# Mamba-like mixer with a gated expert block on one core: a write's low parts computed first, narrow products spread, the first step of the last stage reordered

**Profile.** How to read it: one execution, slowest core, us unless ns; L and a number is a source line. 1 busy time by engine, 2 the same in 40 slices (tenths; PEclk the granted TensorE clock), 3 DMA queues, 4 the chain that set the end, 5 groups by cost and what they waited for, 6 DMA issues and landing times.

```text
span 998.2 us, 15647 instructions
## 1 busy us (share of the span) xinstructions
PE 908.4 (91%) x4658; PEld 705.1 (71%) x4658; DVE 751.2 (75%) x2015; ACT 535.2 (54%) x1037; POOL 468.1 (47%) x533
## 2 busy tenths in 40 slices
PE   3999999998686887876999999999999999999997
PEld 3787888886454554544777877777777877787776
DVE  5776878575686778777777878787878787787875
ACT  2777677778898879885333333333323333333330
POOL 2164578887686778876543433144133441340000
PEclk8999999999688889788999999999999999999999
DMA  5236775546446344533520412214014131040001
GB/s 172 85 88 214 195 193 146 167 78 211 138 135 170 118 138 141 174 110 126 196 87 21 169 34 82 94 42 168 24 39 147 42 123 66 21 168 21 21 4 40
DMA packets 63690, 110.07 MB, mean 110 GB/s; under 512 B 18539, under 2 KB 44437, under 8 KB 60565
## 3 DMA queue, kind: packets, MB, share of 16 engines
q1 hardware_dynamic: 54388, 90.23, 28.2%
q0 software_dynamic: 7168, 18.03, 6.3%
q10 hardware_dynamic: 2080, 1.19, 0.6%
HBM read 61.51 MB, written 47.92 MB: 110 GB/s over the span
## 4 chain that ended last, share of the span: by engine, by line
PE 62%; DVE 11%; DMA 11%; ACT 5%; issue 5%; SPq 3%; POOL 2%; ACTq 0%; DVEq 0%; POOLq 0%
PE bank L1440 32%; PE bank L1163 6%; PE bank L1376 5%; DMA bc_scratch<-r 4%; PE bank L1349 4%; DMA bl<-bc_scratch 3%; SPq L459 2%; PE bank L1404 2%; PE bank L1300 2%; PE bank L1173 2%; PE bank L1191 2%; PE bank L1388 1%; DMA score_scratch<-score 1%; DMA res_gate_scratch<-rg 1%; PE bank L1227 1%
## 5 line engine op out<-in xcount | busy, mean ns | idle before, releaser
L798 POOL TENSOR_TENSOR ssm<-ssm,rg 128x512 f32<-128x512 f32 x30 | 35.2, 1194 | 256.0 <-DVE ssm L1927 256.0
L1440 PE MATMUL bank<-wexph,xhl 128*128 128x512 f32 x512 | 144.0, 403 | 0.0
L1440 PE MATMUL bank<-wexph,cr 128*128 128x512 f32 x512 | 143.1, 401 | 0.0
L786 POOL DMA_INDIRECT xtm<-y_scratch,idxu x112 | 110.2, 984 | 61.3 <-issue 30.3
L1440 PEld LDWEIGHTS bank<-wexph,xhl 128*128 128x128 f32 x512 | 93.2, 188 | 22.5 <-DVE xf L2033 1.7
L1440 PEld LDWEIGHTS bank<-wexph,cr 128*128 128x128 f32 x512 | 93.4, 188 | 21.9 <-DVE ysb L2033 1.7
L729 POOL TENSOR_TENSOR sm<-sm,rg 128x512 f32<-128x512 f32 x80 | 102.5, 1282 | 12.7 <-DVE rg L1853 7.0
L1853 DVE TENSOR_TENSOR rg<-rg,bank 128x512 f32<-128x512 f32 x112 | 72.4, 679 | 40.5 <-PE bank L1300 32.7
L973 ACT ACTIVATE rg<-dists,aown 128x512 f32<-128x512 f32 x128 | 82.0, 719 | 0.2
L1440 PE MATMUL bank<-wexpl,xhl 128*128 128x512 f32 x256 | 80.6, 396 | 0.0
L1440 PE MATMUL bank<-wexpl,cr 128*128 128x512 f32 x256 | 80.4, 395 | 0.0
(11 more groups left out here) (314 smaller groups left out, 2081.2 us busy)
## 6 DMA issues: line engine op xcount, KB each, us to landing
xin<-in_x SPq DMA_DIRECT2D x16, 1024.0 KB, 5.6
res_gate_scratch<-rg SPq DMA_DIRECT2D x16, 1024.0 KB, 10.6
rg<-res_gate_scratch SPq DMA_DIRECT2D x8, 2048.0 KB
y_scratch<-ysb SPq DMA_DIRECT2D x16, 512.0 KB, 3.6
out<-stage SPq DMA_DIRECT2D x16, 512.0 KB, 2.7
rows_scratch<-stage SPq DMA_DIRECT2D x8, 580.0 KB, 8.3
bc_scratch<-r SPq DMA_DIRECT2D x16, 288.0 KB, 3.4
rows_scratch<-xr SPq DMA_DIRECT2D x6, 580.0 KB, 8.3
```

What stands on the lines that cost most here:

```text
L786: pool.indirect_dma_start(out=xtm[:, t, h * P:(h + 1) * P], out_offset=None, in_=y_d[b // GB].rearrange("q p s c -> (q p s) c"), in_offset ...
L1440: last = pe.matmul(bank[4 + i][:, :], x_[:, k, i * P:(i + 1) * P], w[:, 2 * ep * KC + k:2 * ep * KC + k + KC + 1:KC, :], start=(n + k == 0 ...
```

**Old kernel.**

| stretch, us | what runs | PE busy | DVE busy | ACT busy | POOL busy | granted clock |
|---|---|---|---|---|---|---|
| 0 to 160 | first stage | 139.88 | 115.17 | 109.12 | 77.64 | 0.94 |
| 400 to 440 | chunks | 31.13 | 29.98 | 35.66 | 33.91 | 0.84 |
| 440 to 480 | last chunks, front of step 0 | 28.83 | 28.59 | 21.14 | 25.53 | 0.78 |
| 600 to 700 | steps of the third stage | 99.19 | 80.16 | 33.51 | 31.88 | 1.00 |

**Computes.**

```python
def conv(x):                                   # x: (8, 256, 32, 32), normalised over the channels
    xz = silu(einsum('oc,bchw->bohw', in_w, x) + in_b)
    x_ssm, res, gate = split(xz, 3, axis=1)    # 256 channels each
    xf = silu(depthwise_conv3(x_ssm) + dw_b)
    perm = argsort(score(mobius))              # one order of the 1024 tokens for each of 2 heads
    dbc = einsum('oc,bcn->bon', dbc_w, xf) + dbc_b          # dt, B (8), C (8) of each head
    dt, B, C = softplus(dbc[0]), dbc[1:9], dbc[9:17]
    x_h, dt, B, C = (gather(v, perm) for v in (xf, dt, B, C))
    # h_t = exp(dt A) h_{t-1} + dt B_t x_t ;  y_t = C_t h_t + D x_t
    y = gather(selective_scan(x_h, dt, -exp(A_log), B, C, D), argsort(perm))
    return silu(einsum('oc,bchw->bohw', out_w, y * silu(gate) + res) + out_b)

x = x + conv(ln(x))
t = tokens(x); n = ln(t)
w = softmax(n @ gate_w + gate_b); w = where(w >= 0.1, w, 0); w = w / sum(w)
t = t + sum_e w[:, e] * (n @ exp_w[e] + exp_b[e])           # 8 experts
```

**Patch.**

- VectorE, each chunk: rows_low of the next chunk (four subtractions) goes ahead of whole_kernel of the chunk before (two additions).
- VectorE, last chunk: low_z goes ahead of the second product with a decay, and the residual reads silu's result from PSUM (ScalarE leaves it there).
- TensorE, last chunk and after: out_proj of step 0 goes ahead of y_of of chunk 14; the last chunk's y_of is split, and its products with the states (y_states) go ahead of the transposes of normalised rows.
- ScalarE, last chunk: the copy of the columns comes after all decays.
- First stage, TensorE: dbc in two halves around the second half of in_proj's last block, and the next image's first in_proj block between and behind the transposes. GpSimd: the rest of softplus's front comes behind deviations.

```diff
--- before.py
+++ after.py
@@ -589,7 +589,7 @@
 
             TERMS = 7
 
-            def softplus_front(b):
+            def softplus_power(b):
 
                 own = Steps(pool, soft_front, b)
                 pool.wait_ge(neg_ready.sem, neg_ready.at(b, 2))
@@ -597,6 +597,10 @@
                 own.settle()
                 own.did(pool.tensor_scalar(sp[:, 2, :], sp[:, 1, :], 2.0, None, ALU.add))
                 own.settle()
+                return own
+
+            def softplus_ratio(own):
+
                 own.did(pool.tensor_tensor(sp[:, 2, :], sp[:, 2, :], minus[:, :], ALU.pow))
                 own.settle()
                 own.did(pool.tensor_tensor(sp[:, 2, :], sp[:, 2, :], sp[:, 1, :], ALU.mult))
@@ -669,9 +673,10 @@
                 if b == NB - 2:
                     scatter_order(1, 1)
                 if b:
-                    softplus_front(b - 1)
+                    front = softplus_power(b - 1)
                 deviations(b + 1)
                 if b:
+                    softplus_ratio(front)
                     softplus_back(b - 1)
                 if 1 <= b <= WEXP_PARTS:
                     low_experts(b - 1)
@@ -707,11 +712,11 @@
                 pool.wait_ge(xn1_full[k].sem, xn1_full[k].at(NB, 0))
             gather_rows(Chunk(0))
             gather_rows(Chunk(1))
-            softplus_front(NB - 2)
+            softplus_ratio(softplus_power(NB - 2))
             up_to_token(Chunk(0))
             softplus_back(NB - 2)
             up_to_token(Chunk(1))
-            softplus_front(NB - 1)
+            softplus_ratio(softplus_power(NB - 1))
             pool.wait_ge(rows_stored[0].sem, rows_stored[0].at(NB // 2, 0))
             gather_rows(Chunk(2))
             gather_rows(Chunk(3))
@@ -1027,6 +1032,12 @@
                     act.activation(tcm[:, m, :], bank[banks[m]][:, :], ACT.Silu,
                                    bias=outb[:, m:m + 1]).then_inc(m3_free[m].sem, 1)
 
+            def first_silu_t():
+                for m in range(KC):
+                    act.wait_ge(m3_full[m].sem, m3_full[m].at(0, 1))
+                    act.activation(bank[FRONT_BANKS[m]][:, :], bank[FRONT_BANKS[m]][:, :], ACT.Silu,
+                                   bias=outb[:, m:m + 1]).then_inc(m3_free[m].sem, 1)
+
             def copy_t(v, par, banks):
                 for f in range(2):
                     act.wait_ge(t_full[f].sem, t_full[f].at(v, 1))
@@ -1063,10 +1074,9 @@
                 for h in range(HEADS):
                     y_rows(Chunk(CHUNKS - 3), h)
                 z_high(0)
-                decays(last, 2, 5)
+                decays(last, 2, S)
                 columns(last)
-                decays(last, 5, S)
-                silu_t(0, FRONT_BANKS)
+                first_silu_t()
                 states_by_tile(last)
                 for h in range(HEADS):
                     y_rows(c, h)
@@ -1150,9 +1160,9 @@
                                             xtm[:, TPH * hf + i, k * P:(k + 1) * P], ident[:, :])
                     last.then_inc(xn1_full[k].sem, 1)
 
-            def in_proj(b, par, lo, hi):
+            def in_proj(b, par, lo, hi, halves=(0, 1)):
                 for m in range(lo, hi):
-                    for hf in range(2):
+                    for hf in halves:
                         cols = slice(hf * HALF, (hf + 1) * HALF)
                         if m == 0:
                             for k in range(KC):
@@ -1164,15 +1174,17 @@
                                                  start=(n + k == 0), stop=(n + k == 3))
                         last.then_inc(mm_full[hf].sem, 1)
 
-            def dbc_by_tokens(b):
-
-                pe.wait_ge(xf_ready.sem, xf_ready.at(b, KC))
-                pe.wait_ge(dbc_used.sem, dbc_used.at(b, 0))
-                for t in range(NT):
+            def dbc_by_tokens(b, lo=0, hi=NT):
+
+                if lo == 0:
+                    pe.wait_ge(xf_ready.sem, xf_ready.at(b, KC))
+                    pe.wait_ge(dbc_used.sem, dbc_used.at(b, 0))
+                for t in range(lo, hi):
                     for k in range(KC):
                         last = pe.matmul(bank[D_BANK][:, t * HEADS * R:(t + 1) * HEADS * R], xf[:, k, t * P:(t + 1) * P],
                                          wdbc[:, k, :], start=(k == 0), stop=(k == KC - 1))
-                last.then_inc(dbc_full.sem, 1)
+                if hi == NT:
+                    last.then_inc(dbc_full.sem, 1)
 
             def rows_by_tokens(b, lo, hi):
 
@@ -1251,15 +1263,21 @@
 
             def batch(b):
                 par, ahead = b % 2, b + 1 < NB
-                in_proj(b, par, 0, 1)
+                if b == 0:
+                    in_proj(b, par, 0, 1)
                 if ahead:
                     x_by_tokens(b + 1)
                 if ahead:
                     in_proj(b, par, 1, 5)
                     normalised_x(b + 1)
-                    in_proj(b, par, 5, MI)
-                    dbc_by_tokens(b)
-                    rows_by_tokens(b, 0, 4)
+                    in_proj(b, par, 5, MI, (0,))
+                    dbc_by_tokens(b, 0, TPH)
+                    in_proj(b, par, 5, MI, (1,))
+                    dbc_by_tokens(b, TPH, NT)
+                    rows_by_tokens(b, 0, 2)
+                    in_proj(b + 1, 1 - par, 0, 1, (0,))
+                    rows_by_tokens(b, 2, 4)
+                    in_proj(b + 1, 1 - par, 0, 1, (1,))
                 else:
                     in_proj(b, par, 1, 3)
                     pe.wait_ge(consts_ready, 1)
@@ -1300,18 +1318,27 @@
                     pe.matmul(bank[BC_BANK + s % 3][:, :], bl[c.two][:, s, :], cr[c.two][:, s, :], start=True,
                               stop=True).then_inc(bc_full[s % 3].sem, 1)
 
-            def y_of(c, i):
+            def y_states(c, i):
 
                 pe.wait_ge(hx_ready.sem, hx_ready.at(c.q, 1))
+                pe.wait_ge(y2_used[i].sem, y2_used[i].at(c.q, 0))
+                pe.matmul(bank[SY_BANK + i][:, :], cwt[c.four][:, :],
+                          hx[c.two][:, GB * i:GB * (i + 1), :].rearrange("p t c -> p (t c)"),
+                          start=True, stop=False, skip_group_check=True)
+
+            def y_kernel(c, i):
+
                 pe.wait_ge(k_ready.sem, k_ready.at(c.q, 2))
-                pe.wait_ge(y2_used[i].sem, y2_used[i].at(c.q, 0))
-                dst = bank[SY_BANK + i]
-                pe.matmul(dst[:, :], cwt[c.four][:, :], hx[c.two][:, GB * i:GB * (i + 1), :].rearrange("p t c -> p (t c)"),
-                          start=True, stop=False, skip_group_check=True)
                 for b in range(GB):
-                    last = pe.matmul(dst[:, b * P:(b + 1) * P], kbd[:, GB * i + b, :], xr[c.row][:, GB * i + b, 0:P],
+                    last = pe.matmul(bank[SY_BANK + i][:, b * P:(b + 1) * P], kbd[:, GB * i + b, :],
+                                     xr[c.row][:, GB * i + b, 0:P],
                                      start=False, stop=(b == GB - 1), skip_group_check=True)
                 last.then_inc(y2_full[i].sem, 1)
+
+            def y_of(c, i):
+
+                y_states(c, i)
+                y_kernel(c, i)
 
             def body(q):
                 c = Chunk(q)
@@ -1323,12 +1350,12 @@
                 products(c, 3, 4)
                 if q == CHUNKS - 2:
                     first_y_by_channels(0)
+                if q == CHUNKS - 1:
+                    out_proj(0, FRONT_BANKS)
                 if q:
                     y_of(Chunk(q - 1), 0)
                 else:
                     rows_by_tokens(NB - 1, 0, 1)
-                if q == CHUNKS - 1:
-                    out_proj(0, FRONT_BANKS)
                 products(c, 4, 6)
                 if q == CHUNKS - 2:
                     first_y_by_channels(1)
@@ -1480,13 +1507,15 @@
 
             chunks(body)
             t_by_tokens(0, FRONT_BANKS)
+            for h in range(HEADS):
+                y_states(Chunk(CHUNKS - 1), h)
             normalised_by_channels(0, xn0, FRONT_BANKS)
-            y_of(Chunk(CHUNKS - 1), 0)
+            y_kernel(Chunk(CHUNKS - 1), 0)
             logits(0, 0)
             pe.wait_ge(wexp_low, WEXP_PARTS)
             experts(0, 0, 0, 1)
             logits_by_tokens(0)
-            y_of(Chunk(CHUNKS - 1), 1)
+            y_kernel(Chunk(CHUNKS - 1), 1)
             experts(0, 0, 1, 2)
             for h in range(HEADS):
                 pe.wait_ge(y2_used[h].sem, y2_used[h].at(CHUNKS, 0))
@@ -1872,16 +1901,16 @@
             def body(q):
                 c = Chunk(q)
                 times_decay(c, 0)
+                if q + 1 < CHUNKS:
+                    rows_low(Chunk(q + 1))
                 if q:
                     whole_kernel(Chunk(q - 1))
-                if q + 1 < CHUNKS:
-                    rows_low(Chunk(q + 1))
+                if q == CHUNKS - 1:
+                    low_z(0)
                 if q + 1 < CHUNKS:
                     distances(Chunk(q + 1))
                 times_decay(c, 1)
                 times_decay(c, 2)
```

(12 more changed lines are left out.)

**Effect.** Change in run time: -1.5%.

The changed kernel takes 985.95 us (median of 4 runs, 977.22 to 988.88) against 997.57 us (4 runs), a ratio of 0.9851 with a 95% interval of 0.981 to 0.9893.

A forecast was written before the change was run, and what follows sets the result against it. TensorE was taken to bound the third stage and most of the first, and a ring through the store and read back the chunks. 996.9 - 8.5 (chunks) - 3 (step 0) - 0.5 (first stage) = 984.9, forecast 985 us, range 977 to 992.

The forecast's parts named there:

- step 0: After the chunks: y_states (1.71 + 1.05 us) moves into the wait for the norm, residual comes sooner; about 3 us off.
- the chunks' ring: Chunks: whole_kernel's 1.39 us leaves the loop through rows_low, store and read back; 18 us at most, 8.5 us off taken.
- 0.6 us net: Chunks: gain taken for each of 14, as ScalarE could give up only 1.4 us and some chunks hardly waited.
- The exchange of waits: Chunks: whole_kernel ends 0.74 us later, and the second product waits for it.
- the first stage at 0.5 us: First stage: the same products, spread, on a full engine; 0.5 us off.
- The other side: Chunks: VectorE waits for ScalarE's late high parts ahead of whole_kernel, each of 14 grows 0.74 us; 1004 us; slower 0.04.

**Why the forecast time was right, and one of its terms was not.**

- **The sum.** 985 us was forecast, 12.0 us off: 8.5 from the chunks, 3 from step 0, 0.5 from the first stage. Measured were 985.95 us, 11.6 us off. The terms of the chunks and of step 0 were about right. That the total is right as well is luck, since two errors cancel: the first stage gives ten times its term when changed alone, and about 5 us of the parts' sum are lost when all are together. Alone the parts gave 8.1 us (chunks), 4.9 us (TensorE's order in the first stage) and 4.0 us (step 0), 17 in all. These are differences of medians, and the four runs of the changed kernel alone lie between 977.2 and 988.9 us, so the 5 us are themselves known to some microseconds only.

- **The main cause is the chunks' ring.** A chunk's length is set by a ring: first product, first decay product, low parts of the next operands (rows_low), their store to DRAM and read back, next first product. The prediction took the 1.39 us of whole_kernel, which stood ahead of rows_low on VectorE, out of this ring, and took 0.6 us of it as net for each of 14 chunks (8.4 us, written as 8.5). With rows_low put ahead of whole_kernel alone the kernel took 988.8 us against 996.9, 8.1 us or 0.58 us a chunk. With that order alone undone in the changed kernel it took 993.2 us against 986.0. The traces agree. From the first to the last read back of bl the chunks took 198.1 to 201.5 us in the five kernels with the old order, 200.0 on the mean, and 190.7 to 194.2 us in the three with the new one and all gathers, 192.3 on the mean; 6 of these 7.7 us are idle time of TensorE. The ring can be split at two marks, the issue of the store and the issue of the last read back (mean of 15 chunks, us):

| trace | read back to next store | store to its read back | chunk |
|---|---|---|---|
| before | 6.56 | 6.65 | 13.21 |
| order swapped alone | 5.89 | 6.91 | 12.80 |
| whole change | 5.82 | 7.12 | 12.94 |
| whole change, GpSimd's old order | 6.13 | 6.59 | 12.71 |
| swapped, half of the gathers | 5.62 | 6.65 | 12.27 |

- **Where the rest of the 1.39 us went.** In 7 of the 15 chunks with the order swapped alone, and in 10 of 15 with the whole change, the first leg is 4.7 to 5.7 us, so it shrank by about the full 1.4 us; in the others it stayed at 6 to 8 us, and what held it there was not traced. On the mean it gave 0.4 to 0.7 us. Then in two of three traces the second leg gave 0.3 to 0.5 us back. In the chunk looked at, the store is now issued 0.7 us behind the gather of token rows, where it was 2.3 us behind it. From 300 to 430 us its median landing rose from 3.4 to 4.0 us with the order swapped alone and to 4.5 us with the whole change; with the swap and half of each gather left out it was 3.3 us. With GpSimd's old order in the whole change it was 3.4 us, and the second leg gave nothing back. So the slower store behind a gather is a part of the answer, and its share is not measured. The prediction did not have this term. Its 0.6 us net came from ScalarE, which is idle for 11% of a chunk and so could give up 1.4 us at most; no run tested that limit, and that the guess came out is luck too. The Trainium skill, "DMA: Bandwidth & Descriptors", section "Queues, rings and completion order", says that each DMA engine takes turns between the queues that have work for it; the store's later read back close behind a gather agrees with that, and the page has no price for it.

- **The exchange of waits was foreseen.** The prediction said that the second product would wait longer for kbd. PE's wait for bl fell from 29.3 to 15.9 us, its wait for kbd rose from 9.8 to 23.1 us; with the order swapped alone they were 15.1 and 21.2 us.

- **The failed term: the first stage at 0.5 us, "the same products, spread, on a full engine".** The prediction took a busy engine for one at its full rate. In the kernel before, 32 products of 34 columns and 16 transposes stand together; behind the narrow products the granted clock is 0.59, a mix of the two levels 1.2 and 2.4 GHz, and the transposes take between 3.1 and 3.5 us in six of the seven images. In the changed kernel they take 2.1 us in each, at clock 1.00 where it was looked at. TensorE's new order alone made the kernel 4.9 us faster, and dbc's split alone, with the transposes left in one piece, 4.0 us; with either the transposes took 2.1 us in every image seen. The number of slow images also goes with the length of the first stage where its order is the old one: with six, five, five and three of seven slow, the first read back of bl was issued at 249.8, 247.9, 245.6 and 243.2 us. PE was counted busy all through the slow stretch, so its busy share could not show this; the transposes' own durations did, and they stood in the timeline that the prediction was read from (3.46 us in one place). The Trainium skill, "TensorE: Matmul & The Clock Gate", section "Part 1: The HAM clock gate", says that the clock gate follows how busy TensorE has been recently. This trace agrees only if busy is not what the profile counts: it counts 3.90 of 3.90 us while the clock is on its way down.

- **Why the parts do not add up.** The change also puts deviations (a step of the next image's layer norm on GpSimd) ahead of softplus's second slow power, 2.9 us long. With it TensorE comes to the last image's first chunk sums 11.1 us after GpSimd has issued the first gather of token rows, and the rows are not in; with the old GpSimd order, in three traces with TensorE's or dbc's new order, it comes 13.8 to 14.1 us after, and they are. In the changed kernel it idles 2.9 us, then runs 6.1 us at a granted clock of 0.50. In both traces with this GpSimd order the first read back is issued at 244.4 and 244.9 us; in the three with TensorE's or dbc's new order and the old GpSimd order, at 237.8 to 241.5. With GpSimd's order alone put back in the changed kernel it was issued at 237.8 us, without that idle time, and the kernel took 980.9 us against 995.2, 14.3 us less where the whole change gave 11.6. In those two traces TensorE comes to the sums at the same time (219.9 and 220.1 us), and the gather is issued 2.5 us later in the changed kernel. The wait and the slow stretch account for 5.8 us between the two traces. In the times of the whole kernels the difference is 2.7 us and within the noise, so that this is where the 5 us went is likely, and not shown.

- **Step 0 was right.** About 3 us were forecast from y_states in the norm's shadow and an earlier residual; alone the changes gave 4.0 us, and the stretch from the last read back to the next image's x went from 49.4 to 46.6 us. How much each of the two gave was not run apart.

- **The other side did not come.** The prediction's risk was that VectorE waits for ScalarE's high parts ahead of whole_kernel in every chunk, for 1004 us. With the swap alone the chunks took 192.0 us, where five kernels without it took 198.1 to 201.5. VectorE waited for ScalarE's high parts once in all the chunks, 1.8 us with the swap alone and 2.0 us in the changed kernel.

**What to carry to other kernels.**

Where a chain runs through a round trip to memory, put the work that starts the trip ahead of all that merely follows from it, and look at what other transfers are then in flight beside it. Where the ring gives back less than was taken out, a second traffic beside the trip is one thing to look for. On an engine that is busy all the time, compare the durations of like instructions in different places: if the same transposes take 3.2 us here and 2.1 there, look at what stands ahead of them. Before an engine is made to arrive sooner, look whether what it waits for next arrives sooner too; here the wait cost its own length and then a stretch at half the clock.

**What the runs showed of the hardware.**

- Behind 32 products of 34 columns, back to back with PE counted busy for 3.90 of 3.90 us, the granted clock fell to 0.59 in the next 3.2 us. With six products of 512 columns between two halves of 16 it stayed at 1.00 in the stretch shown, and the transposes took 2.1 us in every image seen of five kernels. The fall does not come in each image: in four traces with the old order the transposes took 3.1 to 3.6 us in six, five, five and three of seven images, and 2.04 or 2.05 us in the others.
- After 2.9 us of idle time PE's next 6.1 us were at a granted clock of 0.50; four products of 512 columns took 2.05 us, against 1.18 us. After 2.05 us of idle time, in the changed kernel without the swap, the next 5.9 us were at 0.71.
- A store of 288 KB took 3.4 us to land (median of ten); 4.0 and 4.5 us in two kernels that mostly issue it close behind two indirect gathers, 3.4 us in a third with the same two gathers, and 3.3 us in the kernel with one gather.
